# Maxima by query halves, expert tiles across the batch boundary, and weights split in the second linear stage

### Which function is being tuned?

```python
x = layernorm(x + linear_attn(x, Wq, bq, Wk, bk, Wv, bv, Wo, bo))   # phi = elu + 1, causal running sums
# softmax attention on rmsnorm(x, g1)
scores = einsum("bhqd,bhkd->bhqk", rope(q), rope(k)) * 8 ** -0.5      # causal: -inf above the diagonal
h = x + (softmax(scores) @ v) @ wo
# experts on rmsnorm(h, g2); hidden width 384, top 2 of 8
topw, topi = top_k(softmax(n @ w_router), 2);  topw /= sum(topw)
y = h + sum_k topw_k * ((silu(n @ wg[topi_k]) * (n @ wu[topi_k])) @ wd[topi_k])
out = layernorm(x + y)
```

### What does the change do?

Attention now goes over "blocks" of one head group and one half of the queries, all first halves before all second halves. The maxima are finished per block: 11 pieces for a first half and 27 for a second, then a negation, a turn, a store and a load of their own, so eight per batch instead of four. 24 pieces remain in `between`, which shrinks from 34 to 27 slots, and the others are spread over the first 34 or so steps of `attend`. The first 8 tiles of a batch's experts run one `between` earlier than the other 15; `between(0)` gets 8, the next two 23 each, and 38 stay after the last `attend`. The routing moves into the chunks of `linear`. The expert weights are fetched and split in `linear(1)` and the down weights fetched during the first `attend`. The last normalisation of batch 2 is placed among the last tiles.

```diff
-STEPS = [(qb, kt, kt == 0, kt == 4 * qb + 3) for qb in range(2) for kt in range(4 * qb + 4)]
-
-NS = len(STEPS)
-ATT = G * NS
+BLOCKS = [(g, qb) for qb in range(2) for g in range(G)]
+STEPS = [(i, kt) for i, (_, qb) in enumerate(BLOCKS) for kt in range(4 * qb + 4)]
+ATT = len(STEPS)
+START = [STEPS.index((i, 0)) for i in range(len(BLOCKS))] + [ATT]
 CHUNKS = G * NT
 LAG = 3
+STAGES = 4
+SPLIT_AT = [2 * e + 2 for e in range(2 * E - 1)] + [CHUNKS - 1]
...
-L_TURN, L_OT, L_WO, L_SUM, L_SQ, L_RMS, L_RSB, L_NRM, L_NT, L_ROUTER, L_LOGITS = 1, 3, 6, 7, 9, 11, 13, 15, 18, 22, 26
-SPLIT_AT = (2, 4)
-L_PICK, L_PICK2, L_COUNT, L_PLACE, L_TILE, L_LANE, L_OWNER, L_MAP, L_INDEX, L_GAP, L_WEIGHTS = range(100, 111)
-ROUTE_AT = {L_PICK: 1, L_PICK2: 2, L_COUNT: 3, L_PLACE: 13, L_TILE: 14, L_LANE: 15, L_OWNER: 16, L_INDEX: 17, L_MAP: 18}
-LAST_AT = {L_TURN: 0, L_OT: 0, L_WO: 2, L_SUM: 3, L_SQ: 3, L_RMS: 4, L_RSB: 5, L_NRM: 6, L_NT: 7, L_ROUTER: 8, L_LOGITS: 9,
-           L_PICK: 9, L_PICK2: 10, L_COUNT: 10, L_PLACE: 11, L_TILE: 11, L_LANE: 12, L_OWNER: 13, L_INDEX: 14, L_MAP: 15,
-           L_GAP: 16, L_WEIGHTS: 17}
+ALL_PIECES = [(i, k) for i, (_, qb) in enumerate(BLOCKS) for k in range(len(PIECES[qb]))]
+
+
+
+
+L_TURN, L_OT, L_WO, L_SUM, L_SQ, L_RMS, L_RSB, L_NRM, L_NT, L_ROUTER, L_LOGITS = 1, 3, 5, 6, 7, 9, 10, 11, 15, 18, 20
+L_PICK, L_PICK2, L_COUNT, L_PLACE, L_TILE, L_LANE, L_OWNER = 21, 22, 25, 26, 27, 29, 31
+L_MAP, L_INDEX, L_GAP, L_WEIGHTS = range(100, 104)
+ROUTE_AT = {L_INDEX: 2, L_MAP: 3}
+LAST_AT = {L_TURN: 0, L_OT: 0, L_WO: 1, L_SUM: 2, L_SQ: 2, L_RMS: 3, L_RSB: 4, L_NRM: 4, L_NT: 5, L_ROUTER: 6, L_LOGITS: 7,
+           L_PICK: 7, L_PICK2: 8, L_COUNT: 9, L_PLACE: 9, L_TILE: 10, L_LANE: 10, L_OWNER: 11, L_INDEX: 12, L_MAP: 13,
+           L_GAP: 14, L_WEIGHTS: 15}
...
+E_ROPE, E_V, E_MAX = 8, 12, 18
+E_TILE = (10, 1, 1)
+SLOTS = 27
+AHEAD = 8
+FROM = [max(0, (b - 1) * TILES + AHEAD) for b in range(B)] + [B * TILES]
+LAST_FINAL = tuple(FROM[B] - FROM[B - 1] + n for n in (-3, -2, -1, 0, 1, 1))
+
+
+A_JOBS = (36, 37, 38, 39, 40, 41, 42, 43, 45, 46, 47)
+A_EXP, A_MAX0, A_PHI = 43, 44, 44
 E_EARLY = 2
-MAX_IN_EXPERTS = 50
-A_MAX, MAX_ATT_STEPS = 2, 28
+MAX_IN_EXPERTS = 24
+MAX_ATT_STEPS = 34
 A_GAP, A_WEIGHTS = 1, 3
 A_GATHER = (4, 5, 6, 7, 16, 17, 18, 19)
-A_SLOTS = tuple(range(26, 34))
+A_SLOTS = tuple(range(24, 32))
+A_SLOTS2 = tuple(range(36, 43))
 A_FINAL = (13, 22, 23, 24, 25, 26, 27)
 
 
 def max_plan():
 
     where = [("experts", n, MAX_IN_EXPERTS * (n - E_MAX + 1) / (SLOTS - E_MAX)) for n in range(E_MAX, SLOTS)]
-    rest = G * len(PIECES) - MAX_IN_EXPERTS
-    where += [("attend", n, MAX_IN_EXPERTS + rest * (n + 1 - A_MAX) / MAX_ATT_STEPS) for n in range(A_MAX, A_JOBS[0])]
+    rest = len(ALL_PIECES) - MAX_IN_EXPERTS
+    where += [("attend", n, MAX_IN_EXPERTS + rest * (n + 1) / MAX_ATT_STEPS) for n in range(A_JOBS[0])]
...
+def tile_step(b, n):
+
+    k = FROM[b] + n - E_TILE[b]
+    return k if FROM[b] <= k < FROM[b + 1] + 2 else None
+
+
+def groups_at(k, lo, hi):
+
+    first = [divmod(k, TILES)] if k == lo else []
+    ahead = [divmod(k + 2, TILES)] if lo < k + 2 < hi else []
+    return [(b, s // 4) for b, s in first + ahead if s % 4 == 0]
...
-            def load_max(b, g):
-
-                u = b * G + g
+            def load_max(b, i):
+
+                u, (g, qb) = b * len(BLOCKS) + i, BLOCKS[i]
                 wait_then(mparts_ready, u + 1)
-                sp.dma_start(max_parts.rearrange("i j (t q) -> (j t) i q", q=P),
+                sp.dma_start(max_parts[i].rearrange("i j (t q) -> (j t) i q", q=P),
                              MPARTS[:, :, :]).then_inc(mparts_stored, 16)
                 wait_then(mparts_stored, 16 * (u + 1))
-                src = max_parts.rearrange("i (j o) t -> o i j t", o=2)
+                src = max_parts[i].rearrange("i (j o) t -> o i j t", o=2)
                 for o in range(2):
-                    sp.dma_start(QS[64 * o + ROWS:64 * o + ROWS + 3, 2 * g:2 * g + 2, :],
+                    sp.dma_start(QS[64 * o + ROWS:64 * o + ROWS + 3, 2 * g:2 * g + 2, half(qb)],
                                  src[o]).then_inc(max_loaded[g], 16)
 
...
-                for g in range(1, G):
-                    load_max(b, g)
+                for i in range(1, len(BLOCKS)):
+                    load_max(b, i)
+                if not b:
+                    sp.dma_start(WD[:, :, :], wd.rearrange("e (t p) d -> p (e t) d", p=P)).then_inc(down_loaded, 16)
...
 
             def attend(b, beside):
                 for at in range(ATT):
-                    if at % NS == 0:
-                        pe.wait_ge(max_loaded[at // NS], 32 * (b + 1))
+                    if at in START:
+                        g, qb = BLOCKS[START.index(at)]
+                        pe.wait_ge(max_loaded[g], 64 * b + 32 * (qb + 1))
...
             def between(b):
 
                 for n in range(SLOTS):
-                    if b and n >= E_TILE:
-                        expert_tile(b - 1, n - E_TILE, early_pieces(n))
+                    k = tile_step(b, n)
+                    if k is not None:
+                        expert_tile(k, FROM[b], FROM[b + 1], b + 1, early_pieces(n))
                     else:
                         max_pieces(b + 1, early_pieces(n))
-                    for step in (L_COUNT, L_INDEX):
-                        if n == ROUTE_AT[step]:
-                            soft_output(b, step)
+                    if n == ROUTE_AT[L_INDEX]:
+                        soft_output(b, L_INDEX)
                     prepare(b + 1, n, False)
 
             def last_experts():
-                for n in range(TILES + 2):
-                    expert_tile(B - 2, n, [])
+                pe.wait_ge(o_copied, B * 16)
+                for k in range(FROM[B - 1], FROM[B] + 2):
+                    expert_tile(k, FROM[B - 1], FROM[B], None, [])
                     for step in (L_TURN, L_OT, L_WO, L_NT, L_ROUTER, L_COUNT, L_INDEX):
-                        if n == LAST_AT[step]:
+                        if k - FROM[B - 1] == LAST_AT[step]:
                             soft_output(B - 1, step)
-                for n in range(TILES + 2):
-                    expert_tile(B - 1, n, [])
 
             expert_at = {}
...
             def linear(b):
+                if b == 1:
+                    pool.wait_ge(pv_done, ATT)
+                    for e in range(STAGES):
+                        stage_weights(e)
                 for n in range(CHUNKS):
                     wait_then(ls_copied, b * CHUNKS + n + 1)
                     causal(WORK[:, n % 4, :].rearrange("p (j q) -> p j q", j=J), J, ls_masked)
                     if b and n in (8, 12):
                         add_bias(b, n == 12)
+                    if b == 1 and n - 1 in SPLIT_AT[0:2 * E - STAGES]:
+                        stage_weights(STAGES + SPLIT_AT.index(n - 1))
                 if not b:
                     add_bias(b, False)
...
             def load_slots(b, tiles):
 
-                if b < B - 2 and tiles[0] == 0:
+                if tiles[0] == 0:
                     pool.wait_ge(index_ready, b + 1)
                     pool.wait_ge(rows_stored, 16 * (b + 1))
-                    if b:
-                        pool.wait_ge(up_full, b * TILES)
-                if b < B - 2 and tiles[0] == 8:
-                    pool.wait_ge(lpv_done, (b + 3) * CHUNKS)
+                    if b < B - 1:
+                        pool.wait_ge(lpv_done, (b + 2) * CHUNKS)
+                    else:
+                        pool.wait_ge(pv_done, B * ATT)
+                        pool.wait_ge(piece_full, B * NF)
+                if tiles[0] == AHEAD:
+                    pool.wait_ge(up_full, FROM[b + 1])
+                if tiles[0] == 2 * AHEAD:
+                    pool.wait_ge(lpv_done, min(b + 3, B) * CHUNKS)
                     if b:
                         pool.wait_ge(slots_turned, b * GROUPS)
...
                     if b >= 2 and at in A_GATHER:
                         gather(b - 2, A_GATHER.index(at))
-                    if 0 < b < B - 1 and at in A_SLOTS:
-                        load_slots(b - 1, [A_SLOTS.index(at)])
+                    if b and at in A_SLOTS:
+                        load_slots(b - 1, [AHEAD + A_SLOTS.index(at)])
+                    if b == B - 1 and at in A_SLOTS2:
+                        load_slots(b - 1, [2 * AHEAD + A_SLOTS2.index(at)])
 
             def stage_weights(e):
...
             for b in range(B - 1):
                 attend(b)
                 linear(b + 1)
                 if b:
-                    load_slots(b - 1, range(8, TILES))
+                    load_slots(b - 1, range(2 * AHEAD, TILES))
+                load_slots(b, range(AHEAD))
                 between(b)
-            load_slots(B - 2, range(TILES))
             attend(B - 1)
             load_slots(B - 1, range(TILES))
             for b in (B - 2, B - 1):
...
-                    idx = turned * NPC + NPC - 1
```

(99 more changed lines are left out.)

251 lines of the change are left out of this document (105 added, 146 removed).

### Where does the old version spend its time?

How to read it: one execution, slowest core, us unless ns; L and a number is a source line. 1 busy time by engine, 2 the same in 40 slices (tenths; PEclk the granted TensorE clock), 3 DMA queues, 4 the chain that set the end, 5 groups by cost and what they waited for, 6 DMA issues and landing times. The chain is left out here.

```text
span 1302.6 us, 24555 instructions
## 1 busy us (share of the span) xinstructions
PE 1024.2 (79%) x8488; PEld 582.2 (45%) x8488; DVE 832.2 (64%) x1930; ACT 588.2 (45%) x984; POOL 385.5 (30%) x576
## 2 busy tenths in 40 slices
PE   3674279998954799989978987989988987897880
PEld 1452123334621243347765332357774332297880
DVE  7526588874467788643768788654668887045345
ACT  1242016576510255665532554755442644745550
POOL 7250001123400013345200433346125441203704
PEclk7596589999976899999999999989988999989995
DMA  3531510015005000251242100351254000011312
GB/s 101 158 93 52 123 37 3 3 40 145 19 25 121 18 3 11 60 134 32 45 120 46 51 19 13 82 123 36 53 131 86 20 18 2 18 46 44 85 34 65
DMA packets 67710, 75.38 MB, mean 58 GB/s; under 512 B 12662, under 2 KB 49270, under 8 KB 67590
## 3 DMA queue, kind: packets, MB, share of 16 engines
q1 hardware_dynamic: 49414, 54.40, 16.8%
q0 software_dynamic: 6016, 13.38, 4.6%
q10 hardware_dynamic: 12160, 6.03, 1.6%
HBM read 49.00 MB, written 24.77 MB: 57 GB/s over the span
## 5 line engine op out<-in xcount | busy, mean ns | idle before, releaser
L974 ACT ACTIVATE WORK<-PS 128x1024 f32<-128x1024 f32 (+3 forms) x384 | 292.7, 813 | 330.6 <-PE PS L718 329.6
L1382 DVE TENSOR_REDUCE MXP<-PS 128x1 f32<-128x512 f32 (+3 forms) x608 | 361.4, 654 | 80.1 <-PE PS L664 40.9
L1073 POOL TENSOR_SCALAR_AFFINE_SELECT WORK<-WORK 128x256 f32<-128x256 f32 (+1 forms) x384 | 191.6, 506 | 603.1 <-ACT WORK L974 514.1
L661 PE MATMUL PS<-KS,QS 128*128 128x512 bf16 (+3 forms) x768 | 239.2, 349 | 91.0 <-DVE MXP L1382 48.5
L718 PE MATMUL PS<-QS,KS 128*128 128x512 bf16 (+3 forms) x768 | 183.3, 335 | 9.0 <-ACT WORK L974 5.7
L661 PEld LDWEIGHTS PS<-KS,QS 128*128 128x128 bf16 x768 | 76.3, 100 | 241.4 <-DVE MXP L1382 169.0
L735 PE MATMUL PS<-WORK,VS 128*9 128x512 f32 (+3 forms) x1536 | 161.0, 491 | 6.9 <-POOL WORK L1073 6.1
L718 PEld LDWEIGHTS PS<-QS,KS 128*128 128x128 bf16 x768 | 65.5, 99 | 92.1 <-ACT WORK L974 45.5
L664 PE MATMUL PS<-CSTB 128*128 128x128 bf16 x512 | 104.4, 231 | 0.0
L939 ACT COPY WORK<-PS 128x512 f32<-128x512 f32 x128 | 74.3, 589 | 64.2 <-PE PS L549 64.0
L1618 DVE TENSOR_TENSOR WORK<-WORK,PS 128x384 f32<-128x384 f32 x92 | 50.6, 550 | 72.6 <-ACT WORK L1022 39.1
(11 more groups left out here) (209 smaller groups left out, 1431.4 us busy)
## 6 DMA issues: line engine op xcount, KB each, us to landing
q_parts<-PARTS SPq DMA_DIRECT2D x48, 128.0 KB, 2.4
QS<-q_parts SPq DMA_DIRECT2D x64, 96.0 KB
KS<-k_parts SPq DMA_DIRECT2D x64, 96.0 KB
slot_out<-WORK ACTq DMA_DIRECT2D x20, 256.0 KB
QS<-q_parts SPq DMA_DIRECT2D x64, 64.0 KB
KS<-k_parts SPq DMA_DIRECT2D x64, 64.0 KB
k_parts<-PARTS SPq DMA_DIRECT2D x24, 128.0 KB, 2.4
XT<-in_x_cols SPq DMA_DIRECT2D x4, 512.0 KB, 3.7
```

The source lines that it names most:

```text
L661: last = nc.tensor.matmul(PS[:, bank, m * n:(m + 1) * n], QS[:, 2 * g + j // 2, tile(qt)], KS[:, 4 * g + j, k0:k0 + n], start=True, stop=n ...
L974: nc.scalar.activation(probs[:, at % 2, 2 * pair:2 * pair + 2, 0:n], PS[:, 2 * pair:2 * pair + 2, 0:n], ACT.Exp, scale=SCALE).then_inc(exp ...
L1073: pool.affine_select(out=v, in_=v, compare_op=ALU.is_ge, fill=0.0, base=0, pattern=[[0, heads], [1, P]], channel_multiplier=-1).then_inc(d ...
L1382: nc.vector.tensor_reduce(MXP[:, slot, heads[0]:heads[0] + len(heads), qt], src, AX.X, ALU.max).then_inc(ring_read, 1)
```

### How long did it take before?

| what | before |
|---|---|
| two timed runs | 1296.04 us each |
| the profiled execution | 1304.34 us, span 1302.6 us |
| PE busy | 1024.2 us (79%) |
| DVE busy | 832.2 us (64%) |
| ACT busy | 588.2 us (45%) |
| POOL busy | 385.5 us (30%) |
| maxima on VectorE (L1382) | 361.4 us, 608 instructions |
| silu of an expert tile (L1022) from 1145 to 1250 us | 39 instructions, one per tile |

### What did the forecast say?

TensorE sets the pace in most stages, small vector steps and loading where the change acts. Terms: -18 + 3 - 12 + 7 - 18 + 11 + 8 = -19 us, some 10 us more from shorter waits: 1267 us, range 1240 to 1294.

### Did it help?

Slower: a run takes 3.6% more time than it did.

| | before | after |
|---|---|---|
| timed runs, median | 1296.04 us | 1344.55 us (1341.12 and 1347.99) |
| ratio, 95% interval | | 1.0357, [1.0308, 1.0406] |
| the profiled execution, its span | 1304.34 us, 1302.6 us | 1341.12 us, 1339.4 us |
| PE busy | 1024.2 us | 1022.3 us |
| DVE busy | 832.2 us | 858.3 us |

The change makes the kernel 3.6% slower. TensorE is busy for as long as before; VectorE is busy for 26 us more. The medians are 48.5 us apart and the profiled spans only 36.8 us, since the profiled execution of the kernel before took 8 us more than its two timed runs. First the stretches of the kernel after that stand where the earlier trace rows stood (sum and count of each engine, granted clock, DMA share, GB/s).

What follows compares the result with a forecast made beforehand.

Steps and rivals of the forecast that it cites:

- The turns: Four more turns of the maxima per batch: most hides where TensorE is the limit, +8 us for all sixteen.
- full price for a turn as the way to lose: Sixteen extra turns cost their full 2.5 us, weight splits and denser routing delay linear stages: 1310 us; chance of slower 0.09.
- The moved pieces: The 26 maximum pieces going from between to attention cost about the same on either side; VectorE needs 0.68 us per wide one.
- The wait at the head of attention: Head of each attention stage: the first block needs a smaller maximum, so a shorter wait saves some 10 us.
- Routing: Moves from the head of three between stages into the linear ones: -18 us and +11 us.
- The tiles: Eight expert tiles leave the end, -18 us, and go into the gap around 400 us, +3 us.
- The weights: Staging and splitting expert weights leaves the first prepare stage, -12 us, and lands in the second linear stage, +7 us.

### Why was the prediction wrong?

The forecast was 1267 us, within 1240 to 1294; measured were 1344.6 us for 1296.0. The direction was wrong, and most of the mechanism with it.

**The main cause is that the maxima by query halves, with what they bring along (eight turns a batch for four, and projections pushed into the last steps of attention), cost more than they give.** A turn is the way of finished maxima through TensorE: VectorE negates them, TensorE transposes them, VectorE splits the result. With the halves alone, put on the kernel before, the time rose by 2.3% (1327.0 us), of the 3.6% of the whole change. The runs took that apart:

| part, alone on the kernel before | ratio | about |
|---|---|---|
| every turn of the maxima done twice (16 turns more) | 1.0203 | +26 us |
| projections for the next batch from step 36 instead of 32 | 1.0169 | +22 us |
| halves with 50 pieces ahead of attention, as before | 1.0437 | +56 us |
| halves with 24 pieces ahead, as in the change | 1.0231 | +31 us |
| routing in the linear stage | 1.0116 | +15 us |

The last column is the difference of the medians or the ratio times 1296 us, which lie within 2 us of each other. The first two make up 48 of the 56 us of the third. The difference of the third and fourth, some 27 us, is the one large gain. Halves and routing together are 46 of the 48 us, which would leave the weights and the eight tiles near nothing. That such prices can be added is an assumption that no run tested, and each has an error of 3 to 8 us either way.

- **The turns: mis-sized.** The prediction counted 8 us for sixteen more turns, since most would hide beside TensorE. They cost 26 us when each turn was done twice, 1.6 us each, though with some 6 us of waits for a store in it. VectorE's work on them didn't hide: in the first attention three more turns made VectorE busy for 98.0 us instead of 93.3 and the stage 126.9 us long instead of 122.3. In the changed kernel their place in a step adds to it. All pieces of a turn's step stand behind the turn, and the turn behind the step's scores and values, so VectorE was idle for 28.0 us in sum before 22 of the 32 turns' first operations, for 12.2 us before 12 of 16 in the kernel before. With up to three pieces put ahead of the turn, this fell to 2.1 us and the changed kernel took 1321.9 us, some 20 us less. The same edit on the kernel before took it from 12.2 to 3.0 us and gave no time back (ratio 1.0012), so that idle time is not the price of a turn by itself. The prediction had named full price for a turn as the way to lose, but only at 1310 us.
- **The projections: left out.** The diff moved eleven small jobs for the next batch from steps 32 to 46 to steps 36 to 47, because the pieces now last until step 33. The prediction gave this no term. Alone it cost 22 us (1318.3 us): the last twelve steps of the first attention took 34.9 us for 29.3, those of the next two 34.9 and 36.6, and the next linear stage began 1.4 us later after each; the steps ahead gave back 5.6 us in all. Why the same jobs take longer there is shown only in part: TensorE waited 3.9 us for VectorE's results at them in the first attention, for 1.7 us before.
- **The moved pieces: wrong step.** The prediction said that the 26 pieces per batch cost about the same on either side of the start of attention. They are cheaper in attention: with 50 pieces left ahead of it the halves cost 4.4%, with 24 they cost 2.3%. Between these two runs 104 pieces and ten turns change sides, which took 80.8 us less ahead of attention and 53.8 us more in it. In attention a piece shares its time with scores and values; ahead of it TensorE waits for VectorE (TensorE busy for 25.3 and VectorE for 30.9 of 33.9 us ahead of the second attention of the kernel before).
- **The wait at the head of attention: wrong step.** 10 us were counted for a smaller first maximum. There was no such wait to remove. In all four attentions of the kernel before together TensorE waited 2.6 us for maxima on their way through memory:

```profile
engine line waited for: us in total, times, longest us
...
PE PS L718 <- DMA QS<-max_parts: 2.6, 4, 1.6
```

- **Routing: wrong sign.** The move from the between stages into the linear ones was counted as -18 and +11 us, without a row for either, and measured as +15 us when done alone (1311.0 us, ratio 1.0116 with an interval from 1.0057 to 1.0175). The two picks did leave the head of the between stage, but the head became no shorter. By their slots, placing, lanes and owners had stood beside the storing and loading of the stacks, where VectorE has to wait in either kernel; that this is why nothing was gained is the likely reading and was not tested alone. With the routing alone moved, the first maximum of batches 1 to 3 came 0.7 to 2.1 us later after the end of the linear stage, and the linear stages took 0.6 to 1.9 us more.
- **The tiles: mis-sized at both ends.** Eight tiles fewer at the end and eight more in the first between stage were counted as -18 and +3 us. The eight tiles in the first between stage cost about 12 us (70.7 us to the first piece in the changed kernel with the weights back at the start, 58.3 us in the kernel before with the routing alone moved). They stand between the rotations of queries and keys, and so may delay the stacks; that was not tested. The end became 10.8 us shorter, not 18: the last batch's tiles are now reached before its routing and its gathered rows are there, and TensorE waits 7.7 us for these rows, which it did nowhere in the kernel before. The waits of the kernel after from 1215 to 1245 us:

```profile
engine line waited for: us in total, times, longest us
POOL QS L1150 <- DVEq L1575: 49.7, 1, 49.7
...
ACT XN L1025 <- PE PS L804: 8.9, 1, 8.9
...
PE PS L804 <- DMA QS<-token_rows,INDEX: 7.7, 1, 7.7
```

- **The weights: right in kind, off in size.** The gain from taking the splits out of the first prepare stage was put at 12 us, and it is 12.2 us when the changed kernel is compared with itself with the weights back at the start (1340.2 us). The price in the second linear stage was put at 7 us, and is 14.6 us together with the head of the next stage. As a whole the two kernels can't be told apart (ratios 1.0357 and 1.033, with intervals that overlap).

What stays open: the order of the blocks was not run alone. The 8 us that are left between 56 and the sum of the two parts may be its share or only the error of the measurements. Open is also why the late projections cost what they do, and why pieces ahead of the turns help the changed kernel and not the kernel before.

### What carries over to other kernels?

When two engines hand a few banks back and forth, don't count a small operation as hidden because its engine has idle time: here sixteen more turns cost their full 1.6 us each, on an engine that was idle for a quarter of the stage. And halving the data of each turn while doubling their number is a loss (279 ns for 16 rows as for 32). Jobs for the next stage that are spread over the steps of this one are part of the critical path too: a plan that keeps the ring longer and pushes them into the last steps has to be priced by those steps. Work that stands in a wait for a transfer may be free where it stands, so before it is moved "out of the way", look at what the engine does once it is gone: here the move cost 15 us.

### What did the runs show of the hardware?

VectorE's splits of the weights, a cast and a subtraction each, mostly took 0.36 and 0.56 us at the start, and up to 1.86 and 2.09 us in the second linear stage, where GpSimd masks the scores. All 16 together took 15.7 us in the kernel before and 22.3 us after. VectorE's instructions in order of time in the kernel after:

```profile
321.94 0.78 DVE L1591 CAST WG<-WORK 128x384 fp32r<-128x384 f32 x1
322.80 2.09 DVE L1593 TENSOR_TENSOR WG<-WORK,WG 128x384 fp32r<-128x384 f32 x1
325.01 1.86 DVE L1591 CAST WG<-WORK 128x384 fp32r<-128x384 f32 x1
326.94 0.83 DVE L1593 TENSOR_TENSOR WG<-WORK,WG 128x384 fp32r<-128x384 f32 x1
```

And GpSimd's in the same stretch:

```profile
323.03 1.23 POOL L1103 TENSOR_SCALAR_AFFINE_SELECT WORK<-WORK 128x512 f32<-128x512 f32 x2
...
324.76 0.65 POOL L1103 TENSOR_SCALAR_AFFINE_SELECT WORK<-WORK 128x512 f32<-128x512 f32 x1
325.36 1.28 POOL L1126 TENSOR_TENSOR XT<-XT,ROWSB 128x512 f32<-128x512 f32 x1
```

The subtraction of 2.09 us lies beside two masks and the cast of 1.86 us beside a mask and a sum of GpSimd; splits that met neither kept 0.36 and 0.56 us. The Trainium skill, page "SBUF — State Buffer", section "Who interferes with whom", says that a VectorE instruction with two SBUF inputs contends with a GpSimd instruction that reads SBUF. The trace agrees: subtractions that met a mask in the second linear stage took 0.83 to 2.09 us. The same section of the Trainium skill says that VectorE in a two-port mode, which a cast can enter, contends with GpSimd too, and that whoever issues first has the shared ports for its whole instruction. The trace agrees that casts contend. For the order it agrees in part: three casts that began 0.20 to 0.28 us before a mask kept 0.36 us, and three that began during a mask took 0.78 to 1.86 us, but the subtraction of 2.09 us began 0.23 us before its masks. So 16 splits in a stage full of masks are dearer than at the start, by 6.6 us of VectorE's time, which is part of the 14.6 us that the prediction put at 7.
